# Mixture of depths: the index table spread by TensorE part by part, the youngest part first in every queue, and exponentials and square roots in turn

### What does this kernel compute?

```python
# S = 128 tokens of a sequence; 16 heads of 8; the router's 15 highest tokens pass the block
weights = x @ router_w + router_b
topv, topi = top_k(weights, 16)
sel = topi[:15];  sel_mask = weights > topv[-1]
x_sel, w_sel = x[sel], weights[sel]
hn = rmsnorm(x_sel, ln1)
q, k, v = rope(hn @ wq), rope(hn @ wk), hn @ wv
x1 = x_sel + softmax(q @ k.T / sqrt(8) + mask[sel, sel]) @ v @ wo
x2 = x1 + gelu(rmsnorm(x1, ln2) @ w1) @ w2
mod = zeros.at[sel].set(x2 * w_sel) + x * (1 - sel_mask)
out = layernorm(x + mod)
```

### Which lines change?

The index table no longer goes through DRAM. VectorE multiplies the order table with a piece of the identity (`apart`), a matmul with a matrix of ones (`every`) spreads each part's quarter over the partitions in PSUM, and `members(p)` compares it there; the threshold weight is spread by a transpose (`least`). The diagonal operands of all parts are made ahead of the first step, with the rotary angles behind them. The zero fill of `GM[:, 2:4]` moves from GpSimd to ScalarE. Every engine takes the parts of a step youngest first, and square roots, row scalings, sums and exponentials move into the first loop. The constant `f_inv` arrives as 128 rows, `f_token` is loaded first.

```diff
@@ -1916,17 +1919,13 @@
 
         def at_stage(t):
 
-            return [(p, t - p) for p in range(PARTS) if 0 <= t - p < STAGES]
+            return [(p, t - p) for p in reversed(range(PARTS)) if 0 <= t - p < STAGES]
 
         @block.sync
         def _(sp):
+            sp.dma_start(w["token"][:], dram["f_token"]).then_inc(token_in, 16)
             for dst, src in soon:
                 sp.dma_start(dst, src).then_inc(soon_in, 16)
-            sp.wait_ge(pk_sb, 1)
-            sp.dma_start(scratch[:], pack[:]).then_inc(pk_out, 16)
-            sp.wait_ge(pk_out, 16)
-            flat = scratch.rearrange("b k -> (b k)").unsqueeze(0).broadcast_to([S, B * 2 * K16])
-            sp.dma_start(packed.rearrange("p b k -> p (b k)"), flat).then_inc(pk_in, 16)
...
@@ -1941,8 +1940,6 @@
 
         @block.gpsimd
         def _(pool):
-            nc.gpsimd.memset(GM[:, 2:4], 0.0).then_inc(zero_pool, 1)
-
...
-            seq(vec.tensor_copy(pack[:, K16:2 * K16], top[:]))
             settle()
-            seq(vec.tensor_copy(pack[:, 0:K16], idx[:]))
+            seq(vec.tensor_copy(order[:], idx[:]))
             settle()
-            vec.memset(pack[:, KC:K16], -1.0).then_inc(pk_sb, 1)
-
-            dve.wait_ge(soon_in, 16 * len(soon))
...
-            vec.tensor_scalar(turns[:], red[:], -PI_SAFE, None, ALU.max).then_inc(ang_sb, 1)
-            dve.wait_ge(pk_in, 16)
-            vec.tensor_scalar(G[:].rearrange("p g (b k) -> p (g b) k", k=K16), packed[:, :, 0:K16], w["token"][:], None,
-                              ALU.is_equal).then_inc(g_sb, 1)
+            vec.memset(order[:, KC:K16], -1.0).then_inc(or_sb, 1)
+            dve.wait_ge(or_sb, 1)
+            for p in range(PARTS):
+                own = slice(OB * p, OB * p + OB)
+                vec.tensor_tensor(apart[:, own], ident[0:B, own].unsqueeze(2).to_broadcast([B, OB, K16]),
+                                  order[:].unsqueeze(1).to_broadcast([B, OB, K16]), ALU.mult).then_inc(ap_sb, 1)
+            vec.tensor_copy(least[:], top[:, K16 - 1:K16].to_broadcast([B, S])).then_inc(th_sb, 1)
+
+            def members(p):
+                dve.wait_ge(token_in, 16)
+                done(dve, ap_ps, p)
+                vec.tensor_scalar(G[:, PG * p:PG * p + PG].rearrange("p g r -> p (g r)"), ps[:, SPARE[p][0], SPARE[p][1], 0:PG * R],
+                                  w["token"][:], None, ALU.is_equal).then_inc(g_sb, 1)
+
+            def angles():
+                dve.wait_ge(soon_in, 16 * len(soon))
...
+                vec.tensor_scalar(turns[:], red[:], -PI_SAFE, None, ALU.max).then_inc(ang_sb, 1)
 
             def operands(p):
-                dve.wait_ge(g_sb, 1)
-                if p < 2:
-                    dve.wait_ge(zero_act, 1)
-                else:
-                    dve.wait_ge(zero_pool, 1)
+                done(dve, g_sb, p)
+                dve.wait_ge(zero_act, p // 2 + 1)
                 for g in range(PG):
                     last = vec.tensor_copy(diag(p, g), G[:, PG * p + g, :].rearrange("p (b k) -> p b k", b=NB))
                 last.then_inc(gm_sb, 1)
 
             def kept():
-                seq(vec.tensor_tensor(keep[:], wt[:], packed[:, :, 2 * K16 - 1], ALU.is_le))
+                dve.wait_ge(th_ps, 1)
+                seq(vec.tensor_tensor(keep[:], wt[:], ps[:, 2, 0, 0:B], ALU.is_le))
                 settle()
...
@@ -2162,13 +2167,20 @@
 
             stats_by = {}
             counted = 0
+            members(0)
             operands(0)
+            for p in range(1, PARTS):
+                members(p)
+            for p in range(1, PARTS):
+                operands(p)
+            angles()
             kept()
             for t in range(STAGES + PARTS - 1):
                 for p, at in at_stage(t):
                     if at == 0:
                         select(p)
                         mean(p, xs_sb, ms_sb)
+                        scale_rows(p, xsel, std_sb, rs_sb, hn_sb)
                     if at == 2:
                         rotate(p)
                     if at == 3:
@@ -2178,12 +2190,19 @@
                     if at == 4:
                         done(dve, v1_ps, p)
                         own_values(p, 1, 0).then_inc(v1_sb, 1)
-                        done(dve, v2_ps, p)
-                        own_values(p, 2, 1).then_inc(v2_sb, 1)
+                        if p == 0:
+                            done(dve, v2_ps, p)
+                            own_values(p, 2, 1).then_inc(v2_sb, 1)
                     if at == 5:
                         centre(p)
+                        if p + 1 < PARTS:
+                            done(dve, v2_ps, p + 1)
+                            own_values(p + 1, 2, 1).then_inc(v2_sb, 1)
+                        sums(p)
                     if at == 8:
                         attended_rows(p)
+                        mean(p, sq2_sb, ms2_sb)
+                        scale_rows(p, x1, std2_sb, rs2_sb, hn2_sb)
                     if at == 11:
                         final_rows(p)
                     if at == 12:
@@ -2193,20 +2212,9 @@
                     if at == 14:
                         shift(p)
                 for p, at in at_stage(t):
-                    if at == 0:
-                        scale_rows(p, xsel, std_sb, rs_sb, hn_sb)
-                        if p + 1 < PARTS:
-                            operands(p + 1)
                     if at == 4:
                         done(dve, v3_ps, p)
                         own_values(p, 3, 0).then_inc(v3_sb, 1)
-                    if at == 5:
-                        sums(p)
-                    if at == 8:
-                        mean(p, sq2_sb, ms2_sb)
-                for p, at in at_stage(t):
-                    if at == 8:
-                        scale_rows(p, x1, std2_sb, rs2_sb, hn2_sb)
                     if at == 12:
                         statistics(p, 0, ra_sb)
                         counted += OB // 2
@@ -2223,6 +2231,8 @@
             copy = lambda dst, src, **kw: nc.scalar.activation(dst, src, ACT.Copy, **kw)
             nc.scalar.activation(GM[:, 0:2].rearrange("p s g (a c) -> p (s g a) c", c=128),
                                  ident[:].unsqueeze(1).to_broadcast([128, 2 * PG * BD // 128, 128]), ACT.Copy, scale=0.0).then_inc(zero_act, 1)
+            nc.scalar.activation(GM[:, 2:4].rearrange("p s g (a c) -> p (s g a) c", c=128),
+                                 ident[:].unsqueeze(1).to_broadcast([128, 2 * PG * BD // 128, 128]), ACT.Copy, scale=0.0).then_inc(zero_act, 1)
             act.wait_ge(ang_sb, 1)
             nc.scalar.activation(cs[:], turns[:].rearrange("p h k i -> p (h k i)"), ACT.Sin).then_inc(act1, 1)
...
@@ -2294,30 +2304,27 @@
                             for half in range(2):
                                 act.wait_ge(mt_ps, half + 1)
                                 copy(MT[:, 4 * half:4 * half + 4].rearrange("p g r -> p (g r)"), ps[:, 3, half, :]).then_inc(mt_sb, 1)
+                        root(p, ms_sb, std_sb)
                     if at == 1:
                         turned(p, 0, "ln1", ht_ps, ht_sb)
                     if at == 2:
                         copy_values(p)
                     if at == 3:
                         queries_keys(p)
+                    if at == 5:
+                        exps(p)
                     if at == 6:
                         turned_p(p)
                     if at == 7:
                         attended_cols(p)
                     if at == 8:
                         squares(p)
+                        root(p, ms2_sb, std2_sb)
                     if at == 9:
                         turned(p, 1, "ln2", ht2_ps, ht2_sb)
                     if at == 10:
                         gelu(p)
                 for p, at in at_stage(t):
-                    if at == 0:
-                        root(p, ms_sb, std_sb)
-                    if at == 5:
-                        exps(p)
-                for p, at in at_stage(t):
-                    if at == 8:
-                        root(p, ms2_sb, std2_sb)
                     if at == 13:
                         final_root(p)
                     if at == 14:
@@ -2328,12 +2335,20 @@
             mm = nc.tensor.matmul
             TURNS = (0, 2, 4, 6, 1, 3, 5, 7)
             nc.tensor.transpose(ps[0:B, 2, 0, 0:S], wt[:], ident[:]).then_inc(pe1, 1)
+            for p in range(PARTS):
+                done(pe, ap_sb, p)
+                mm(ps[:, SPARE[p][0], SPARE[p][1], 0:PG * R], every[:],
+                   apart[:, OB * p:OB * p + OB].rearrange("p b k -> p (b k)"), start=True, stop=True).then_inc(ap_ps, 1)
+            pe.wait_ge(th_sb, 1)
+            nc.tensor.transpose(ps[:, 2, 0, 0:B], least[:], ident[0:B, 0:B]).then_inc(th_ps, 1)
 
             def window(b):
                 return slice(b // 2 * 32, b // 2 * 32 + 32)
 
             def gather(p):
                 done(pe, gm_sb, p)
+                if p >= 1:
+                    pe.wait_ge(k_sb, 1)
                 for g in range(PG):
```

(57 more changed lines are left out.)

### What did one profiled run look like?

How to read it: one execution, slowest core, us unless ns; L and a number is a source line. 1 busy time by engine, 2 the same in 40 slices (tenths; PEclk the granted TensorE clock), 3 DMA queues, 4 the chain that set the end, 5 groups by cost and what they waited for, 6 DMA issues and landing times. The chain is left out here.

```text
span 2091.0 us, 53208 instructions
## 1 busy us (share of the span) xinstructions
PE 1914.6 (92%) x17959; PEld 1357.9 (65%) x17959; DVE 1374.2 (66%) x3130; ACT 1127.4 (54%) x2454; POOL 814.6 (39%) x809
## 2 busy tenths in 40 slices
PE   7999879999979999999997999998999999997575
PEld 6999746666644444444444775447888888887464
DVE  4777769999834545545545993436777777777546
ACT  4777568888833333333334652334656556564326
POOL 1212168888813333333333440003444444443140
PEclk9999879999979999999998998999999999999777
DMA  4521211211115112112010004763232322321102
GB/s 177 155 40 30 46 42 54 57 54 52 50 42 170 71 52 81 49 73 81 40 81 1 0 2 198 304 276 93 80 88 76 87 79 84 88 75 51 52 2 81
DMA packets 132801, 167.97 MB, mean 80 GB/s; under 512 B 7545, under 2 KB 121465, under 8 KB 122873
## 3 DMA queue, kind: packets, MB, share of 16 engines
q1 hardware_dynamic: 132004, 166.51, 24.4%
q10 hardware_dynamic: 720, 0.46, 0.1%
HBM read 117.90 MB, written 48.79 MB: 80 GB/s over the span
## 5 line engine op out<-in xcount | busy, mean ns | idle before, releaser
L882 POOL TENSOR_TENSOR c_gu<-c_tb,c_sg 128x512 f32<-128x512 f32 x128 | 162.1, 1266 | 331.7 <-PE c_ps_y L927 164.7
L1518 POOL TENSOR_TENSOR e_pn<-e_p,e_rc 128x1232 f32<-128x1232 f32 x64 | 219.4, 3428 | 179.0 <-DVE e_rc L1751 179.0
L1016 ACT ACTIVATE c_sg<-c_ps_a 128x512 f32<-128x512 f32 x160 | 95.6, 597 | 239.1 <-PE c_ps_b L912 238.9
L1603 PE MATMUL e_ps<-e_vo,EW 128*128 128x128 f32 x1280 | 173.8, 275 | 2.9 <-ACT EW L1671 2.9
L1572 PE MATMUL e_ps<-cT,e_g 128*128 (+1 forms) x1024 | 166.8, 296 | 5.2 <-ACT EW L1658 5.2
L1671 ACT ACTIVATE EW<-e_ps 128x512 f32<-128x512 f32 (+1 forms) x192 | 99.9, 523 | 124.3 <-PE e_ps L1592 124.3
L911 PE MATMUL c_ps_a<-c_h,w_c_w 128*128 128x512 f32 x320 | 166.9, 603 | 0.0
L912 PE MATMUL c_ps_b<-c_h,w_c_w 128*128 128x512 f32 x320 | 164.3, 595 | 0.0
L927 PE MATMUL c_ps_y<-c_gu,w_c_w 128*128 128x512 f32 x320 | 163.3, 592 | 0.5 <-POOL c_gu L882 0.5
L1603 PEld LDWEIGHTS e_ps<-e_vo,EW 128*128 128x128 f32 x1280 | 158.9, 192 | 3.8 <-issue 3.8
L1559 PE MATMUL e_ps<-EW,e_xT 128*128 128x308 f32 x512 | 149.5, 433 | 12.4 <-ACT EW L1658 12.4
(11 more groups left out here) (375 smaller groups left out, 4463.6 us busy)
## 6 DMA issues: line engine op xcount, KB each, us to landing
e_vo<-vo_dram SPq DMA_DIRECT2D x64, 640.0 KB, 4.5
vo_dram<-e_vb SPq DMA_DIRECT2D x38, 1024.0 KB, 3.8
c_cb<-cb_dram SPq DMA_DIRECT2D x32, 1024.0 KB, 5.5
b_vb<-ctxb_dram SPq DMA_DIRECT2D x64, 208.0 KB, 2.4
XT<-xT_dram SPq DMA_DIRECT2D x1, 3584.0 KB, 12.2
a_xa<-x_dram SPq DMA_DIRECT2D x1, 3584.0 KB, 21.6
sums_dram<-a_xa SPq DMA_DIRECT2D x14, 256.0 KB, 3.6
X<-sums_dram SPq DMA_DIRECT2D x7, 512.0 KB
```

The costliest lines, as they stand in the source:

```text
L882: nc.gpsimd.tensor_tensor(gu[:, i % GR, :], tb[:, i % 2, :], sg[:, q, :], ALU.mult).then_inc(gp_sb, 1)
L1518: nc.gpsimd.tensor_tensor(pn[:, s % 2, 0:SC, :], p[:, s % 2].rearrange("p h k -> p k h"), rc[:, s % 2].unsqueeze(1).to_broadcast([S, SC, H ...
L1603: last = nc.tensor.matmul(ps_y[:, 0:D], pT[:, s % 2, j, :], vo[:, s, j, :], start=j == 0, stop=j == PC - 1)
```

### What were the times without the change?

| | before |
|---|---|
| median of 3 runs | 2090.7 us (2089.86 to 2097.2) |
| the profiled execution | 2092.98 us, span 2091.0 us |
| TensorE busy, whole span | 1914.6 us (92%) |
| VectorE busy | 1374.2 us (66%) |
| ScalarE busy | 1127.4 us (54%) |
| GpSimd busy | 814.6 us (39%) |
| first instruction of the phase | at about 1935.5 us |
| first gather matmul | at 1948.27 us |

### Did it help?

New time over old: 0.9971, so close to no change.

The changed kernel takes 2085.9 us (median of 20 runs, 2076.8 to 2090.4), the kernel before 2091.4 us (median of 20). The ratio is 0.9971, with a 95% interval of 0.9963 to 0.9978: about 6 us faster, less than half of the 13 us forecast. The time itself lies inside the range of 2070 to 2087 us, near its upper end. The profiled execution took 2086.16 us, with a span of 2084.2 us.

What follows compares the result with a forecast made beforehand. The last phase, some 155 us, was held bound by the index table's DRAM trip, TensorE's waits between dependent steps and a VectorE-bound tail; 5 + 7 + 3 - 2 = 13 us gave 2078 us, between 2070 and 2087 8 times in 10.

Steps and rivals of the forecast that it cites:

- the head: Start of the mixture-of-depths phase: index table kept out of DRAM, first selection matmul some 7 us earlier, 5 us of it arriving.
- filled waits: Middle of the phase: youngest part first fills half of TensorE's 15 us waiting for normalized rows and attention weights, 7 us.
- TensorE's clock and fewer table loads on ScalarE: Middle of the phase: TensorE staying at its higher clock and ScalarE loading fewer tables, together nearly 3 us gained.
- the tail: Closing stretch, VectorE busy 25.90 of 27.00 us: oldest part's scatter falls behind other parts' matrix work, 2 us taken back.
- the middle: TensorE's waits between short dependent steps: 7 us from filling them, nearly 3 from higher clock and fewer table loads.
- The feared second zero fill: Head: ScalarE's added zero fill, like the 4.04 us one, lasts until about 1943.6, limiting its sine and first copy's gain.
- The strongest way to the other side: In-order VectorE and ScalarE queues, oldest part last: 15 us lost in middle and tail against 5, 2101 us; slower given 0.04.

### Why was the prediction wrong?

The prediction was 13 us faster: 5 from the head, 7 from filled waits, 3 from TensorE's clock and fewer table loads on ScalarE, less 2 for the tail. Measured were about 6 us, ratio 0.9971 (0.9963 to 0.9978). The main cause of the small gain is that the new order made two losses of its own: GpSimd's key spreading ran beside VectorE's rotation and held it up, and ScalarE's last normalizations stood behind the next part's square root. With both taken out by one added wait (GpSimd spreads a part's keys only after the next part's rotation) and one reversed loop (ScalarE's last two stages oldest part first), the kernel took 2079.2 us, ratio 0.9929 (0.9914 to 0.9945), about 15 us faster than before.

The sum can be followed in one trace of each kernel, counted from the phase's first matmul. The changed kernel was 3.3 us ahead at VectorE's first selection, 9.7 us at its last statistic and 3.0 us at the end of the span. So the head gave 3.3 of 5 us, the middle 6.4 of 10, and the tail took 6.7 us where 2 were forecast. Two steps failed most: the tail was put at less than a third of what it cost, and the middle had no term for the new order setting instructions side by side that hold each other up.

- **The head, forecast at 5 us: mis-sized.** The new head alone, in the old order, brought about 2.7 us (ratio 0.9987, 0.9974 to 0.9999), and the first selection on VectorE came 3.3 us sooner in the traces. The first gather moved by 5.7 us where 7 were forecast, as the spreading matmuls of all four parts, 3.78 us, stand ahead of it in TensorE's queue. ScalarE's first copy of gathered rows came 5.3 us sooner, close to the 5 forecast. Then 2 us were lost on TensorE, most of them in the mask matmuls. In the chain that ended last, before and after (start, us, what):

```profile
1951.94 1.51 PE mod_ps L2354 x2
1953.45 0.57 PE mod_ps L2357 x6
1954.02 0.97 PE mod_ps L2354 x2
```

```profile
1942.43 1.55 PE mod_ps L2370 x2
1943.97 1.09 PE mod_ps L2373 x6
1945.07 1.91 PE mod_ps L2370 x2
```

  Three groups took 3.05 us before and 4.55 us after: TensorE's clock rose to 2.4 GHz in the middle of them before, and stayed at 1.2 GHz after. It stayed there in the traces of all five further kernels as well, the one with the old head included, so neither the new head nor the new order is needed for it; what decides when the clock rises is left open. The feared second zero fill on ScalarE wasn't the limit: its sine was done at 1942.96, and the mask copies still waited 1.33 and 1.30 us for TensorE.

- **Filled waits, forecast at 7 us: the mechanism was right, and the step that failed is a term put at nothing, what the instructions that now run side by side cost each other.** TensorE's wait for normalized rows fell from 10.5 to 0.7 us. From the first scores to the last statistic the new order took 83.8 us against 93.3 before, and 83.9 with the old head, so this stretch alone gained 9.5 us. But ahead of it the youngest-first order put two rotations of 0.42 us beside GpSimd's key spreading of 1.89 us; they took 1.67 and 1.89 us, TensorE then waited 2.66 us, and the lead of 3.3 us at the first selection was 0.2 us at the first scores. With the keys spread after the next part's rotation, and nothing else changed, the first scores came 4.3 us sooner and the last statistic 6.0 us sooner; the kernel took 2081.7 us (ratio 0.9954, 0.9937 to 0.9971). Of the 4.3 us, 2.6 are the rotations. In the other 1.7 us TensorE ran the same 28 matmuls in 5.40 instead of 7.07 us, at a granted clock of 1.00 instead of 0.76. The rotation's first half, which reads PSUM and an SBUF tensor, kept its 0.68 us beside the same GpSimd instruction; the part with both inputs in SBUF suffered. The Trainium skill, "SBUF — State Buffer", section "SBUF: two separate sides", says that a VectorE instruction with two SBUF inputs and a GpSimd instruction that reads SBUF take one shared pair of ports by turns, each for its whole length, whichever starts first. The trace agrees: the first rotation started 0.50 us into GpSimd's instruction and ended 0.28 us behind its end.

- **The clock and the table loads, forecast at nearly 3 us: the loads fell, the clock went the other way.** ScalarE's table loads of 1.28 us in the phase fell from 10 to 8. From the phase's first matmul to the last statistic, before and after, the granted clock (third column from the end) fell from 0.77 to 0.72:

```profile
1935.54:2079.81 144.27, 97.31 (x1283) 78.02 (x1283) 84.22 (x272) 60.40 (x125) 34.28 (x17) 0.77 0.12 36
```

```profile
1931.72:2066.28 134.56, 105.81 (x1292) 86.02 (x1292) 86.22 (x272) 54.24 (x108) 30.35 (x16) 0.72 0.07 20
```

  Windows of the changed kernel in the middle:

```profile
1984.00:1992.00 8.00, 6.97 (x190) 5.81 (x184) 6.05 (x12) 1.24 (x4) 2.91 (x2) 1.00 0.01 3
1992.00:2000.00 8.00, 6.05 (x158) 4.79 (x156) 5.80 (x11) 1.11 (x2) 4.48 (x2) 0.83 0.02 4
2000.00:2008.00 8.00, 6.91 (x185) 5.76 (x186) 3.04 (x6) 1.50 (x3) 4.76 (x3) 0.50 0.01 2
2008.00:2016.00 8.00, 8.00 (x124) 7.13 (x111) 4.02 (x8) 2.90 (x5) 3.38 (x2) 0.50 0.01 2
2016.00:2024.00 8.00, 8.00 (x120) 7.59 (x119) 2.29 (x6) 2.88 (x8) 4.99 (x2) 0.50 0.01 2
2024.00:2032.00 8.00, 8.00 (x41) 7.14 (x41) 2.87 (x8) 6.12 (x12) 0.00 (x0) 0.75 0.01 3
```

  The granted clock is 0.50, the 1.2 GHz level, in all three windows from 2000 to 2024, and TensorE is then nearly always busy. The four groups of 64 attention matmuls took 3.60 us each, 14.4 us in all; before, they took 2.04, 2.04, 3.60 and 2.04 us, 9.7 in all. The last three stand in both chains that ended last, at 10.6 us after and 7.5 before, so about 3 us of this lie on the chain beyond doubt. The loss comes with the order: with the new head alone the groups took the same times as before. It isn't what the two mends took out: with both, three of the four groups still took 3.60 us. No kernel with the new order held the clock up there, and what it would be worth in time is left open.

- **The tail, forecast at 2 us back: it took 6.7.** From VectorE's last statistic to the end of the span the kernel before needed 11.2 us and the changed one 17.9. ScalarE's normalization of part 0 waited 4.3 us behind part 1's root, and the last one ended 9.5 instead of 5.1 us after the last statistic. The other 2.3 us lie behind the last normalization, where only stores are left: the span ended 8.4 us after it against 6.1 before. The last three parts' 3 MB went out in one piece from 2070 us on, in the changed kernel (DMA tenths and GB/s in 40 slices of the window 2055 to 2084):

```profile
DMA  0000000000019999800005999999999999996000
GB/s 0 0 0 11 0 0 0 0 0 0 0 34 294 292 290 288 248 0 0 0 0 148 292 292 262 299 287 278 287 261 303 286 277 291 287 290 201 0 0 0
```

  At 290 GB/s these 3 MB need 10.8 us from their start on. With ScalarE's square roots and normalizations oldest part first again, the tail was 14.1 us long and the kernel took 2084.6 us (ratio 0.9962, 0.9950 to 0.9975). That is 3.8 of the 6.7 us. The other 2.9 are left open: VectorE, GpSimd and TensorE kept the youngest part first in that kernel, and no run put them back in the tail.

- **The strongest way to the other side** had named the oldest part served last, in queues that run in order, at 15 us in middle and tail against a head of 5. In the tail it was there, at 6.7 us. In the middle the order gained instead, apart from the collision. The new order with the old head came out at 2091.2 us (ratio 0.9996, 0.9982 to 1.0009), no gain clear of noise.

### What carries over to other kernels?

In this kernel the new order, with the youngest part first, gained 9.5 us where several parts were under way, and lost 6.7 us where the pipeline drained. So an order can be chosen for each stretch by itself: with ScalarE's last two stages oldest part first again, 3.8 us of the tail came back. After any reordering, look for instructions whose own time grew: a VectorE instruction with two SBUF inputs beside a long GpSimd one is such a pair, and a wait on GpSimd's side was the cheaper one here, as its result wasn't needed yet. A lead that is there at one station and gone at the next is found by comparing the times of the same instructions: here VectorE's rotations, and TensorE's matmuls at two clocks. Before a microsecond is read from two traces, look at how far two traces of the same instructions lie apart; here it was about 1 us.

### What was not expected of the hardware?

- A VectorE instruction of 0.42 us took up to 1.89 us beside GpSimd's of 1.89 us. The copy of 1.60 us at the head of the kernel before ended 0.02 us after GpSimd's memset did, so it may have been held in a like way. That isn't shown: neither is left in the changed kernel, and no run took them apart.
- TensorE ran at 1.2 GHz from 2000 to 2024 us in the changed kernel although it was busy 8.00 of 8.00 us in both windows from 2008 on. In the window from 1984 to 1992 it had run at 2.4 GHz while busy 6.97 us of 8, and ahead of the fall it had waited 1.71 us, up to 1996.13.
- TensorE's clock rose at different times in traces of the same instructions: with ScalarE's last two stages reversed, which touches nothing so early, it was at 1.2 GHz for the first 31 us of the phase, busy for 27.39 of them, and in the changed kernel for the first 24, busy for 20.39.
- Stores of the output run at about 290 GB/s, so 1 MB takes 3.6 us, and the last three parts' stores filled about 11 us in one piece at the end.
